# Token copies on two engines, carries in column tiles, a residual on VectorE and roots on ScalarE, in a fused adaLN block on eight cores

## The chip, the cores and the metric

The kernel runs on the 8 cores of one Trainium2 chip, each with one of eight sequences (512 tokens, 128 channels); the cores share nothing while they run. Its time is the device time of the slowest core, in microseconds (us).

## What is computed

For each sequence x, with scales and shifts from a small condition vector:

```python
h = layernorm(x) * (1 + ca) + sa
x = x + ga * gated_delta_attention(h)   # recurrence over 512 tokens, 16 heads of 8
h = layernorm(x) * (1 + cb) + sb
x = x + gb * ffn(h)                     # rmsnorm, softmax attention, rmsnorm,
                                        # shared expert and 2 of 8 experts
```

The recurrence keeps an 8x8 state S for each head: `S = a (S - b (S k) k^T) + b v k^T`, `o = S q`, and its output is projected with Wout. ga and gb are kept at least 0.25 from zero. The root-mean-square norm is `x * rsqrt(mean(x*x) + 1e-6) * w`, the layer norm's epsilon is 1e-5.

## The kernel before, in words

Each engine has a hand-written program; semaphores connect them, and every engine runs its own in order. PE is TensorE, DVE VectorE, ACT ScalarE, POOL GpSimd, SP the engine that issues most transfers. `link` on an engine means that the operation counts up a semaphore for which the engine then waits itself.

The stages: layer norm and projections (to about 21 us); the recurrence in 8 segments of 64 tokens, each in 8 chunks of 8 (to 71 us), computed as if each segment began with an empty state; the *carries*, which add what each segment inherits from the ones before; output projection, residual, second layer norm and first root-mean-square norm (to 93.6 us); softmax attention over 16 head pairs and halves, planned in a list `order` that all engines walk (to about 150 us); then the experts, with the two halves' work interleaved. The weights of the first experts are issued by SP when oT is written, and the second parts' spreads when the projections of attention are split; none of these waits for anything that the change moves except through oT and those projections.

The change touches the stretch of 72 to 93 us. In it, by line:

- L1517, PE: 16 transposes bring the outputs o16 to token rows in PSUM banks 2, 3, 0, 1, four to a bank; each bank counts up `s_t1`.
- L859, ACT (`by_token_out`): four copies move these banks (64 partitions, 512 elements, written with a stride of 8 elements) to tok16, and count up `s_tok`.
- L1524, PE: behind two copies each, two groups of 8 transposes make the carry factors (bank 6, copied to rT by ACT L864) and the segments' own outputs (bank 7).
- L1530, PE: seven transposes of the segment starts sx to banks 4 and 5; ACT L866 and DVE L1142 copy them to sbd, 128x128 block-diagonal matrices.
- L1540, PE: seven matmuls add `sbd[s-1]` times rT onto bank 7; ACT L868 copies it to oT.
- L1546, PE: two matmuls with the identity put x into banks 4 and 5, on which L1559 then accumulates the output projection. Every f32 matmul shows as two records; the transposes as one.
- L1154, L1157, DVE: statistics of the four token tiles, from PSUM, and their variances. ACT L873 copies the new x back to x_tok beside it.
- L1161, DVE: centring. L601 and L602, POOL (`root`): add epsilon, raise to -0.5. L1165, DVE: xf. L879, ACT: squares and their sums. L601 and L602 again: second root. L1169, DVE: xr.
- L1368, PE (`keep_warm`): four matmuls of 512 columns with no use for the result (the fills), once the variances are there. L1564: transposes of xr. ACT L883 and DVE L1172 copy them, half each, to hTf.
- L881, ACT: an exponential of no use, which loads that function's table ahead of attention.
- L1569, PE: the projections to queries and keys, the start of attention; L1551 those to values.

After it, L1585 places the pairs of heads, L1600 makes the scores, of which DVE L1210 takes the maxima, and L1606 hands these back, once a turn.

In the first stage, `by_head` (L1389) makes head-wise projections in column tiles: four matmuls of 32 columns each, at column positions 0, 32, 64 and 96, on 64 moving columns.

```python
for i, b, done in ((1, 6, 2), (0, 7, 4)):
    pe.wait_ge(s_tok, done)
...
pe.wait_ge(s_var2, NT)
keep_warm(WARM_NORM, bank(2), oT[:, :])
for tt in range(NT):
    pe.wait_ge(s_xr, tt + 1)
```

Of the kernel before, what the change touches and what calls it, by code (L numbers as in the profile page):

```python
# [8 lines left out]
ALU = mybir.AluOpType  # L9
ACT = mybir.ActivationFunctionType  # L10
# [3 lines left out]
P = 128  # L14


def adaln_block(nc, x, c, wmod, w_in, w_out, biases, w_attn, w_rout, norms, w_experts, out):
# [6 lines left out]
    T, D = x.shape  # L24
    H = (w_in.shape[1] - 3 * D) // 2
    DH = D // H
    NT = T // P
# [10 lines left out]
    L = T // NSEG  # L38
# [9 lines left out]
    WARM_NORM = 4  # L48
# [26 lines left out]
    with top:  # L75
        def sem(name):
            return top.enter_context(nc.semaphore(name))
# [4 lines left out]
        psum = top.enter_context(nc.psum_tensor("psum", [P, 8, 512], F32))  # L82

        def bank(i):
            return psum[:, i, :]


        x_tok = sb("x_tok", [P, NT, D])
# [94 lines left out]
        s_tok = sem("outputs_by_token")  # L183
# [146 lines left out]
        s_x1 = sem("x1_out")  # L330
# [232 lines left out]
        def _(pool):  # L563
# [33 lines left out]
            def root(s_from, value, src, small, dst, s_to):  # L597

                n = dst.shape[1]
                pool.wait_ge(s_from, value)  # L600
                link(pool.tensor_tensor(above[:, 0:n], src, eps_wide[:, small, 0:n], ALU.add))  # L601
                pool.tensor_tensor(dst, above[:, 0:n], minus_half[:, 0:n], ALU.pow).then_inc(s_to, 1)  # L602
# [91 lines left out]
            root(s_var2, NT, mv[:, :, 1], 0, rstd[:, :], s_rstd2)  # L694
            root(s_rms, NT, sums[:, :], 1, rstd_f[:, :], s_rmss)
# [59 lines left out]
        def _(act):  # L755
# [100 lines left out]
            def by_token_out(turn, g):  # L856
                act.wait_ge(s_t1, turn + 1)
                dst = tok16[:, g // 2, :, :, 4 * (g % 2):4 * (g % 2) + 4].rearrange("t s h r -> t r (s h)")
                act.activation(dst, psum[0:L, g, :].rearrange("t (r c) -> t r c", r=4), ACT.Copy).then_inc(s_tok, 1)  # L859

            for turn, g in enumerate((2, 3, 0, 1)):
                by_token_out(turn, g)
# [8 lines left out]
            for i in range(2):  # L871
                act.wait_ge(s_stats2, 2 * i + 2)
                act.activation(x_tok[:, 2 * i:2 * i + 2, :].rearrange("p t d -> p (t d)"), bank(4 + i)[:, 0:2 * D], ACT.Copy).then_inc(s_x1, 1)  # L873
            act.wait_ge(s_wf, 16 * NWF)
            act.activation(norm_w[:, :], norm_w[:, :], ACT.Copy, scale=float(D) ** 0.5).then_inc(s_normw, 1)
            act.wait_ge(s_normw, 1)
            for tt in range(NT):
                act.wait_ge(s_xf, tt + 1)
                act.activation(t512[:, tt, :], xf[:, tt, :], ACT.Square, accum_out=sums[:, tt:tt + 1]).then_inc(s_rms, 1)  # L879

# [113 lines left out]
        def _(dve):  # L994
# [145 lines left out]
            dve.sem_inc(s_gates, 1)  # L1140
            dve.wait_ge(s_sxT, 2)
# [7 lines left out]
            def row_of(j):  # L1149
                return rows[:, j, :].unsqueeze(1).broadcast_to([P, NT, D])  # L1150

            for tt in range(NT):
                dve.wait_ge(s_ao, tt // 2 * 2 + 2)
                dve.bn_stats(st6[:, tt, :], bank(4 + tt // 2)[:, tt % 2 * D:(tt % 2 + 1) * D]).then_inc(s_stats2, 1)  # L1154
# [4 lines left out]
            for tt in range(NT):  # L1159
                dve.wait_ge(s_x1, 1 + tt // 2)  # L1160
                dve.scalar_tensor_tensor(t512[:, tt, :], x_tok[:, tt, :], mv[:, tt, 0:1], rows[:, 2, :], ALU.subtract, ALU.mult).then_inc(s_centred, 1)  # L1161
            dve.wait_ge(s_centred, NT)
            dve.wait_ge(s_rstd2, 1)
# [3 lines left out]
            dve.wait_ge(s_rmss, 1)  # L1167
# [196 lines left out]
        def _(pe):  # L1364
# [156 lines left out]
            for i, b, done in ((1, 6, 2), (0, 7, 4)):  # L1521
                pe.wait_ge(s_tok, done)
                for s in range(NSEG):
                    last = pe.matmul(bank(b)[:, s * L:(s + 1) * L], tok16[:, i, s].rearrange("p h d -> p (h d)"), ident[0:L, 0:L],  # L1524
                                     is_transpose=True, start=(s == 0), stop=True, skip_group_check=True)
                last.then_inc(s_t2, 1)
# [8 lines left out]
            for s in range(1, NSEG):  # L1535
                if s == 1:
                    pe.wait_ge(s_sbd_act, 1)
                if s == 5:
                    pe.wait_ge(s_sbd_dve, 1)
                last = pe.matmul(bank(7)[:, s * L:(s + 1) * L], sbd[:, s - 1, :], rT[:, s * L:(s + 1) * L], start=False, stop=True, skip_group_check=True)  # L1540
            last.then_inc(s_op_all, 1)

            pe.wait_ge(s_sbd_act, 1)
            pe.wait_ge(s_sbd_dve, 1)
            for i in range(2):
                pe.matmul(bank(4 + i)[:, 0:2 * D], ident[:, :], x_tok[:, 2 * i:2 * i + 2, :].rearrange("p t d -> p (t d)"), start=True, stop=False, skip_group_check=True)  # L1546


            def by_token(b, lhsT, rhs, n=D):
                for tt in range(NT):  # L1550
                    last = pe.matmul(bank(b)[:, tt * n:(tt + 1) * n], lhsT[:, tt * P:(tt + 1) * P], rhs, start=(tt == 0), stop=True, skip_group_check=True)  # L1551
                return last
# [4 lines left out]
            for tt in range(NT):  # L1557
                dst = bank(4 + tt // 2)[:, tt % 2 * D:(tt % 2 + 1) * D]
                pe.matmul(dst, oT[:, tt * P:(tt + 1) * P], w_out_sb[:, :], start=False, stop=True, skip_group_check=True).then_inc(s_ao, 1)  # L1559
# [228 lines left out]
```

## Time and profile before

| | us |
|---|---|
| median of 3 runs | 225.7 |
| lowest, highest | 225.6, 227.39 |
| the profiled execution | 224.05 |
| its span, slowest core (core 0) | 222.3 |
| its spans over the cores | 217.0 to 222.3 |
| PE, PE loads, DVE, ACT, POOL busy on core 0 | 186.5, 125.8, 160.1, 118.6, 136.6 |

The span runs from the first to the last instruction of one core; the time of the execution holds also what lies around it. The profile gives, for each instruction, its start and duration, and what released an engine that waited. The granted clock is the share of TensorE's full clock that it was allowed, 1.0 for 2.4 GHz and 0.5 for 1.2 GHz.

### The profile page before, as it was taken

How to read it: one execution, taken by the hardware profiler on the slowest of the kernel's cores; microseconds unless marked ns; L12 is line 12 of the kernel's file. 1: busy time of each engine (PE TensorE's matmuls, PEld its weight loads, DVE VectorE, ACT ScalarE, POOL GpSimd, SP SyncE). 2: the span in 40 equal slices, each digit the busy share in tenths (PEclk: the TensorE clock that was granted, in tenths of full speed). 3: DMA queues.
4: the chain of work that ended last, by engine and by line, in shares of the span. 5: the costliest groups of instructions: out<-in, count | busy, mean ns of one | idle time of the engine just before them, and what ended most of it. 6: DMA issues, size and time to landing. Idle time of an engine off the chain costs nothing.

```text
span 222.3 us, 4632 instructions; the slowest of 8 cores (217.0 to 222.3 us)
## 1 busy us (share of the span) xinstructions
PE 186.5 (84%) x1693; PEld 125.8 (57%) x1693; DVE 160.1 (72%) x356; ACT 118.6 (53%) x235; POOL 136.6 (61%) x229
## 2 busy tenths in 40 slices
PE   7697697999998698875799797989889399599993
PEld 7575332447998585332234333433349399599992
DVE  6575889999598045389667787878945838958990
ACT  4682395011121721551678778786896457466760
POOL 7857979996990002231566758584872642667991
PEclk9999999999999955899669999999999859889998
DMA  3600000000000005007721122202204300024001
GB/s 87 129 6 3 6 1 0 0 0 3 0 0 3 0 0 142 0 1 134 152 71 25 49 71 73 54 22 70 74 4 116 73 3 0 0 78 115 1 1 47
DMA packets 9862, 8.98 MB, mean 40 GB/s; under 512 B 1360, under 2 KB 8432, under 8 KB 9840
## 3 DMA queue, kind: packets, MB, share of 16 engines
q1 hardware_dynamic: 9552, 8.56, 16.1%
q8 instruction: 13, 0.21, 0.4%
q10 hardware_dynamic: 288, 0.13, 0.2%
q14 instruction: 9, 0.07, 0.1%
HBM read 6.84 MB, written 0.28 MB: 32 GB/s over the span
## 4 chain that ended last, share of the span: by engine, by line
PE 39%; DVE 26%; POOL 19%; issue 7%; ACT 4%; DMA 2%; POOLq 0%; DVEq 0%; SPq 0%; ACTq 0%
DVE negm L1210 11%; POOL act_lo L730 6%; PE psum L1495 6%; POOL rojections_then_products L668 4%; PE psum L1600 4%; PE psum L1389 3%; PE psum L1368 3%; PE psum L1468 2%; POOL tb L648 2%; PE psum L1641 2%; PE psum L1670 2%; PE psum L1671 2%; PE psum L1672 2%; PE psum L1606 2%; ACT tb L859 2%
## 5 line engine op out<-in xcount | busy, mean ns | idle before, releaser
L1210 DVE TENSOR_REDUCE negm<-psum 128x1 f32<-128x512 f32 x64 | 40.8, 684 | 11.3 <-PE psum L1600 9.8
L730 POOL TENSOR_TENSOR act_lo<-parts,act_hi 128x256 fp32r<-128x256 f32 x36 | 28.8, 820 | 17.0 <-ACT act_hi L959 17.0
L910 ACT ACTIVATE ex<-psum 128x1024 f32<-128x1024 f32 x32 | 31.8, 1019 | 4.6 <-PE psum L1626 4.4
L1641 PE MATMUL psum<-ex,v_ext 128*32 128x256 f32 x256 | 21.5, 409 | 2.4 <-ACT ex L910 2.2
L1600 PE MATMUL psum<-ks,qs 64*128 64x512 bf16 x64 | 22.8, 404 | 0.9 <-DVE ks L1200 0.6
L1670 PE MATMUL psum<-h_hi,w_hi 128*128 128x256 f32 x72 | 22.2, 308 | 0.5 <-DVE parts L1312 0.4
L1312 DVE TENSOR_TENSOR parts<-psum,ex 128x256 f32<-128x256 f32 x36 | 14.9, 418 | 9.8 <-ACT ex L948 9.6
L959 ACT ACTIVATE act_hi<-parts 128x256 fp32r<-128x256 f32 x36 | 14.9, 415 | 12.8 <-DVE parts L1319 12.7
L1671 PE MATMUL psum<-h_hi,w_lo 128*128 128x256 f32 x72 | 21.5, 299 | 0.0
L1672 PE MATMUL psum<-h_lo,w_hi 128*128 128x256 f32 x72 | 21.5, 299 | 0.0
L725 POOL TENSOR_TENSOR w_lo<-w_raw,w_hi 128x384 fp32r<-128x384 f32 x18 | 17.9, 998 | 0.5 <-ACT w_hi L925 0.5
L1626 PE MATMUL psum<-qs,ks 64*128 64x256 bf16 x128 | 17.7, 285 | 0.4 <-POOL qs L719 0.4
L1458 PE MATMUL psum<-tb,ident 128*128 128x512 f32 x32 | 14.6, 599 | 2.0 <-DVE tb L1091 1.6
L1670 PEld LDWEIGHTS psum<-h_hi,w_hi 128*128 128x128 f32 x72 | 14.9, 206 | 1.3 <-issue 0.7
L948 ACT ACTIVATE ex<-psum 128x256 f32<-128x256 f32 x36 | 13.4, 373 | 4.1 <-PE psum L1672 4.0
L708 POOL CAST mpad<-negm 128x4 bf16<-128x4 f32 x16 | 3.2, 201 | 19.4 <-DVE negm L1210 19.4
L1672 PEld LDWEIGHTS psum<-h_lo,w_hi 128*128 128x128 f32 x72 | 15.0, 208 | 0.0
L1671 PEld LDWEIGHTS psum<-h_hi,w_lo 128*128 128x128 f32 x72 | 14.9, 207 | 0.0
L678 POOL TENSOR_TENSOR amp<-py,sh 128x1024 f32<-128x1024 f32 x5 | 12.6, 2559 | 1.7 <-ACT py L845 1.7
L1495 PE MATMUL psum<-amp,ident 128*128 128x128 f32 x112 | 12.8, 275 | 0.0
L1495 PEld LDWEIGHTS psum<-amp,ident 128*128 128x128 f32 x112 | 12.7, 192 | 0.1
L1600 PEld LDWEIGHTS psum<-ks,qs 64*128 64x128 bf16 x64 | 6.0, 96 | 11.1 <-issue 5.6
(282 smaller groups left out, 455.1 us busy)
## 6 DMA issues: line engine op xcount, KB each, us to landing
w_raw<-w_experts SPq DMA_DIRECT2D x9, 384.0 KB, 3.3
cb_first<-combine_rows SPq DMA_DIRECT2D x8, 128.0 KB, 3.5
ex<-combine_rows SPq DMA_DIRECT2D x8, 128.0 KB, 3.2
qs<-parts SPq DMA_DIRECT2D x6, 128.0 KB, 3.4
ks<-parts SPq DMA_DIRECT2D x6, 128.0 KB, 3.8
x_tok<-x SPq DMA_DIRECT2D x1, 256.0 KB, 3.1
wmod_sb<-wmod SPq DMA_DIRECT2D x1, 256.0 KB, 2.9
w_attn_sb<-w_attn SPq DMA_DIRECT2D x1, 256.0 KB, 4.0
```

What stands on the lines that cost most here:

```text
L725: pool.tensor_tensor(w_lo[:, e, piece], w_raw[:, e % 2, piece], w_hi[:, e, piece], ALU.subtract).then_inc(s_wlo, 1)
L730: pool.tensor_tensor(act_lo[:, u % NA, :], hid[:, u % NH, :], act_hi[:, u % NA, :], ALU.subtract).then_inc(s_alo, 1)
L910: act.activation(ex[:, n % NX], psum[:, 3 + 2 * (n % 2):5 + 2 * (n % 2), :], ACT.Exp, scale=SCALE).then_inc(s_ex, 1)
L959: act.activation(act_hi[:, u % NA, :], hid[:, u % NH, :], ACT.Copy).then_inc(s_ahi, 1)
L1210: dve.tensor_reduce(negm[:, w % 2, i // 2, i % 2:i % 2 + 1], ring_bank(u), AX, ALU.max, negate=True).then_inc(s_rel_dve, 1)
L1495: last = pe.matmul(bank(4 + f)[:, at:at + C * R], ident[:, :], oprod[:, n % NO, k].rearrange("p i r -> p (i r)"), start=False, stop=(k == ...
L1600: pe.matmul(dst, qs[own, p, tt * P:(tt + 1) * P], ks[own, p, :], start=True, stop=True, tile_position=(64 * g, 0)).then_inc(s_ring, 1)
L1626: last = pe.matmul(bank(3 + 2 * (n % 2) + g)[:, half_of(i)], ks[own, p, kt * P:(kt + 1) * P], qs[own, p, half_of(h)], start=True, stop=Tru ...
L1641: last = pe.matmul(bank(7)[at:at + 32, 0:HT], v_ext[:, 2 * j + i, 2 * p + g, :], ex[:, n % NX, g, half_of(i)], start=first, stop=final, ti ...
L1670: pe.matmul(dst, w_hi[:, e, columns], rhs_hi, start=start, stop=False, skip_group_check=True)
L1671: pe.matmul(dst, w_lo[:, e, columns], rhs_hi, start=False, stop=False, skip_group_check=True)
L1672: return pe.matmul(dst, w_hi[:, e, columns], rhs_lo, start=False, stop=stop, skip_group_check=True)
```

## The change

The four token copies are dealt out: ACT makes those of banks 2 and 0, DVE those of 3 and 1, and the transposes behind wait for one or two of each. The carries' matmuls are cut into four column tiles of 32. The matmuls that put x into PSUM are gone: the output projection goes to banks 0 to 3 from zero, DVE adds x to each tile as it comes and takes the statistics of the sum, and ACT copies nothing back. The two roots are taken by ACT (`Sqrt` with epsilon as bias), followed by a reciprocal on DVE, and leave POOL. The fills are two instead of four.

```diff
@@ -45,7 +45,7 @@
     WARM_SCORES = 1
-    WARM_NORM = 4
+    WARM_NORM = 2
     DECAY_MASK_AT = 1
@@ -691,8 +691,6 @@
             pool.wait_ge(s_wout, 1)
-            root(s_var2, NT, mv[:, :, 1], 0, rstd[:, :], s_rstd2)
-            root(s_rms, NT, sums[:, :], 1, rstd_f[:, :], s_rmss)
@@ -853,13 +851,12 @@
-            def by_token_out(turn, g):
+            def by_token(g):
+                return tok16[:, g // 2, :, :, 4 * (g % 2):4 * (g % 2) + 4].rearrange("t s h r -> t r (s h)"), psum[0:L, g, :].rearrange("t (r c) -> t r c", r=4)
+            for turn, g in ((0, 2), (2, 0)):
                 act.wait_ge(s_t1, turn + 1)
-                dst = tok16[:, g // 2, :, :, 4 * (g % 2):4 * (g % 2) + 4].rearrange("t s h r -> t r (s h)")
-                act.activation(dst, psum[0:L, g, :].rearrange("t (r c) -> t r c", r=4), ACT.Copy).then_inc(s_tok, 1)
-            for turn, g in enumerate((2, 3, 0, 1)):
-                by_token_out(turn, g)
+                act.activation(*by_token(g), ACT.Copy).then_inc(s_tok, 1)
             act.wait_ge(s_t2, 1)
@@ -868,15 +865,16 @@
-            for i in range(2):
-                act.wait_ge(s_stats2, 2 * i + 2)
-                act.activation(x_tok[:, 2 * i:2 * i + 2, :].rearrange("p t d -> p (t d)"), bank(4 + i)[:, 0:2 * D], ACT.Copy).then_inc(s_x1, 1)
             act.wait_ge(s_wf, 16 * NWF)
             act.wait_ge(s_normw, 1)
+            act.wait_ge(s_var2, NT)
+            act.activation(rstd[:, :], mv[:, :, 1], ACT.Sqrt, bias=eps_wide[:, 0, 0:1]).then_inc(s_rstd2, 1)
             for tt in range(NT):
                 act.activation(t512[:, tt, :], xf[:, tt, :], ACT.Square, accum_out=sums[:, tt:tt + 1]).then_inc(s_rms, 1)
+            act.wait_ge(s_rms, NT)
+            act.activation(rstd_f[:, :], sums[:, :], ACT.Sqrt, bias=eps_wide[:, 1, 0:1]).then_inc(s_rmss, 1)
@@ -1138,6 +1136,10 @@
             dve.sem_inc(s_gates, 1)
+            for turn, g in ((1, 3), (3, 1)):
+                dve.wait_ge(s_t1, turn + 1)
+                dve.tensor_copy(tok16[:, g // 2, :, :, 4 * (g % 2):4 * (g % 2) + 4].rearrange("t s h r -> t r (s h)"),
+                                psum[0:L, g, :].rearrange("t (r c) -> t r c", r=4)).then_inc(s_tok_dve, 1)
             dve.wait_ge(s_sxT, 2)
@@ -1146,25 +1148,27 @@
-            def row_of(j):
-                return rows[:, j, :].unsqueeze(1).broadcast_to([P, NT, D])
+            def inverse_root(s_from, dst):
+                dve.wait_ge(s_from, 1)
+                link(dve.reciprocal(dst[:, :], dst[:, :]))
             for tt in range(NT):
-                dve.wait_ge(s_ao, tt // 2 * 2 + 2)
-                dve.bn_stats(st6[:, tt, :], bank(4 + tt // 2)[:, tt % 2 * D:(tt % 2 + 1) * D]).then_inc(s_stats2, 1)
+                dve.wait_ge(s_ao, tt + 1)
+                link(dve.tensor_tensor(x_tok[:, tt, :], x_tok[:, tt, :], bank(tt)[:, 0:D], ALU.add))
+                dve.bn_stats(st6[:, tt, :], x_tok[:, tt, :]).then_inc(s_stats2, 1)
             dve.wait_ge(s_stats2, NT)
...
             for tt in range(NT):
-                dve.wait_ge(s_x1, 1 + tt // 2)
                 dve.scalar_tensor_tensor(t512[:, tt, :], x_tok[:, tt, :], mv[:, tt, 0:1], rows[:, 2, :], ALU.subtract, ALU.mult).then_inc(s_centred, 1)
             dve.wait_ge(s_centred, NT)
-            dve.wait_ge(s_rstd2, 1)
+            inverse_root(s_rstd2, rstd)
             for tt in range(NT):
             dve.wait_ge(s_xf, NT)
-            dve.wait_ge(s_rmss, 1)
+            inverse_root(s_rmss, rstd_f)
             for tt in range(NT):
@@ -1518,8 +1522,9 @@
             pe.wait_ge(s_mseg, 1)
-            for i, b, done in ((1, 6, 2), (0, 7, 4)):
+            for i, b, done in ((1, 6, 1), (0, 7, 2)):
                 pe.wait_ge(s_tok, done)
+                pe.wait_ge(s_tok_dve, done)
                 for s in range(NSEG):
@@ -1537,13 +1542,11 @@
                     pe.wait_ge(s_sbd_dve, 1)
-                last = pe.matmul(bank(7)[:, s * L:(s + 1) * L], sbd[:, s - 1, :], rT[:, s * L:(s + 1) * L], start=False, stop=True, skip_group_check=True)
+                for j in range(4):
+                    rows_j = slice(32 * j, 32 * j + 32)
+                    last = pe.matmul(bank(7)[rows_j, s * L:(s + 1) * L], sbd[:, s - 1, rows_j], rT[:, s * L:(s + 1) * L], start=False, stop=True,
+                                     tile_position=(0, 32 * j), skip_group_check=True)
             last.then_inc(s_op_all, 1)
-            pe.wait_ge(s_sbd_act, 1)
-            pe.wait_ge(s_sbd_dve, 1)
-            for i in range(2):
-                pe.matmul(bank(4 + i)[:, 0:2 * D], ident[:, :], x_tok[:, 2 * i:2 * i + 2, :].rearrange("p t d -> p (t d)"), start=True, stop=False, skip_group_check=True)
@@ -1555,8 +1558,8 @@
             for tt in range(NT):
-                dst = bank(4 + tt // 2)[:, tt % 2 * D:(tt % 2 + 1) * D]
-                pe.matmul(dst, oT[:, tt * P:(tt + 1) * P], w_out_sb[:, :], start=False, stop=True, skip_group_check=True).then_inc(s_ao, 1)
+                dst = bank(tt)[:, 0:D]
+                pe.matmul(dst, oT[:, tt * P:(tt + 1) * P], w_out_sb[:, :], start=True, stop=True, skip_group_check=True).then_inc(s_ao, 1)
             pe.wait_ge(s_var2, NT)
```

## Rows read from the trace of the kernel before

**Rows 1.** Cores: span and mean granted clock of the slowest and the fastest

```profile
core 0: 222.3 us, clock 0.927
core 1: 217.0 us, clock 0.962
```

**Rows 2.** The page's 40 slices of 5.56 us, TensorE's granted clock in tenths

```profile
PEclk9999999999999955899669999999999859889998
```

**Rows 3.** The chain of waits, core 0: start, duration, what (x records)

```profile
72.61 3.88 ACT tb L859 x4
...
76.54 0.76 PE psum L1524 x8
77.30 1.06 PE psum L1530 x4
...
79.12 3.22 PE psum L1540 x14
82.34 1.81 PE psum L1546 x4
84.16 1.72 PE psum L1559 x8
...
85.90 0.51 DVE st L1154 x2
...
86.86 5.59 PE psum L1368 x8
...
93.58 1.97 PE psum L1569 x4
```

**Rows 4.** Groups by form, core 0: count, then busy and mean ns of one

```profile
L859 ACT ACTIVATE tb<-psum 64x512 f32<-64x512 f32 x4 | 3.9, 1124 | 0.7 <-PE psum L1517 0.7
L1050 DVE TENSOR_TENSOR tb<-psum,rojections_then_products 128x448 f32<-128x448 f32 x1 | 1.0, 1032 | 0.2 <-DVE gm L1041 0.2
L797 ACT ACTIVATE rnorm<-ss 128x64 f32<-128x64 f32 x1 | 0.3, 256 | 0.5 <-DVEq L1056 0.5
L1287 DVE RECIPROCAL r<-r 128x2 f32<-128x2 f32 x2 | 0.3, 166 | 0.1
```

**Rows 5.** Timeline of DVE and ACT, core 0: start, duration, [idle before]

```profile
79.02 0.56 DVE L1142 COPY tb<-psum 128x384 f32<-128x384 f32 x1 [6.82 <-PE psum L1530]
...
86.85 1.14 DVE L1161 SCALAR_TENSOR_TENSOR t<-x_tok,mv,rows 128x128 f32<-128x128 f32 x4
88.46 1.14 DVE L1165 SCALAR_TENSOR_TENSOR xf<-t,rstd,rows 128x128 f32<-128x128 f32 x4 [0.47 <-POOL rstd L602]
91.65 0.88 DVE L1169 TENSOR_SCALAR xr<-xf,rstd_f 128x128 f32<-128x128 f32 x4 [2.05 <-POOL rstd_f L602]
...
82.38 0.60 ACT L868 ACTIVATE oT<-psum 128x512 f32<-128x512 f32 x1 [3.40 <-PE psum L1540]
...
90.20 1.28 ACT L881 ACT_TABLE_LOAD   x1
```

**Rows 6.** Timeline of PE on core 3 (L1530, L1540) and core 6 (L1569)

```profile
77.16 0.98 PE L1530 MATMUL psum<-ident,tb 128*128 128x128 f32 x7
78.59 2.69 PE L1540 MATMUL psum<-tb 128*128 128x64 f32 x14 [0.45 <-ACT tb L866]
...
92.49 3.52 PE L1569 MATMUL psum<-hTf,w_attn_sb 128*128 128x512 f32 x4 [0.67 <-DVE hTf L1172]
```

**Rows 7.** Timeline of PE, core 0, head-wise projections of the start

```profile
13.28 1.99 PE L1389 MATMUL psum<-hT,w_lane 128*32 128x64 f32 x128
```

**Rows 8.** Windows, core 6: busy of PE, loads, DVE, ACT, POOL; clock; DMA

```profile
92.00:97.00 5.00, 4.41 (x12) 2.37 (x12) 1.36 (x3) 1.55 (x3) 1.34 (x2) 0.66 0.00 0
```

**Rows 9.** The chain of waits, core 0: maxima handed back in attention

```profile
105.47 0.27 PE psum L1606 x2
...
108.63 0.37 PE psum L1606 x2
...
112.96 0.33 PE psum L1606 x2
```

More of the change, by code:

```diff
@@ L182, in adaln_block @@
         s_t1 = sem("outputs_transposed")
-        s_tok = sem("outputs_by_token")
+        s_tok = sem("outputs_by_token_act")
+        s_tok_dve = sem("outputs_by_token_dve")
         s_t2 = sem("outputs_transposed_again")
@@ L329, in adaln_block @@
         s_var2 = sem("ln2_variances")
-        s_x1 = sem("x1_out")
         s_centred = sem("x1_centred")
```

## The prediction

> **What bounds the kernel now.** I read the cores view first. The slowest core, core 0, needs 222.3 us at a mean granted clock of 0.927, the fastest, core 1, 217.0 us at 0.962 [rows 1]. So the time is the slowest core's, and each core has its own stretches of low clock. The profiled execution took 224.05 us: 1.7 us around its longest span. The median of three runs is 225.7 us, so I carry differences over to the median.
>
> Next the clock line of the page: TensorE is at full clock (2.4 GHz) up to slice 13 and at half (1.2 GHz) in slices 14 and 15, 77.8 to 88.9 us, and again in part of 105 to 117 us [rows 2]. Then the chain of waits across 72 to 96 us, where all edits lie. It is serial: four token copies on ScalarE, 3.88 us; the second batch of transposes; the transposes of the segment starts; the seven carry matmuls, 3.22 us; a wait for oT that is overrun by two matmuls that copy x into PSUM, 1.81 us; the output projection; statistics; fills; and the first projections of attention at 93.58 [rows 3]. No engine is full here; what counts is which hand-over comes last. After this stage attention needs its inputs at once, so a shift of the projections shifts the rest.
>
> **The change, part by part** (times of core 0).
>
> *Token copies on two engines.* Now ScalarE makes them one after another; its last ends at 76.49 and the second batch of transposes starts at 76.54 [rows 3]. Split, ScalarE makes two: 72.61 plus one step (3.88 less one whole copy of 1.12, over three: 0.92) plus 1.12 is 74.65 [rows 3, 4]. VectorE has been idle for 6.82 us when it starts at 79.02 [rows 5], that is since 72.2, so its two copies displace nothing. Their price isn't in the trace: 64 partitions, 512 elements, read from PSUM, written with a stride. Below: L1142 copies 384 elements without a stride in 0.56 us, some 0.69 for 512 [rows 5]. Above: L1050, whose writes are strided, takes 1.032 for 448, some 1.17 for 512 [rows 4]. I take 1.0, near L1050, since the stride nearly doubles ScalarE's copy too (1.12 [rows 4] beside 0.60 for oT [rows 5]). The second group of transposes is there at about 73.1, so VectorE ends at 74.1 and, its second copy directly behind, at 75.15. The batch starts at 75.2 rather than 76.54: gain 1.35 (1.75 with copies of 0.69, 1.05 with 1.17). The two ends differ because the slower engine decides.
>
> *Segment-start transposes.* From their start to the carries core 0 needs 1.82 us (77.30 to 79.12) [rows 3], as its clock fell there; on core 3, at full clock, 1.43 (77.16 to 78.59) [rows 6]. 1.35 us earlier they run ahead of the fall: gain 0.4 (0 to 0.4).
>
> *Carries in column tiles.* Seven f32 matmuls of 128 columns become 28 of 32 columns each, 56 records for 14. The head-wise projections of the start have that form: 128 records of 128x32 on 64 columns in 1.99 us [rows 7], 15.5 ns each, so 56 take 0.87 us at full clock. This stage is at half clock on core 0; the projections of attention took 1.97 us at full and 3.52 at half, a factor of 1.8 [rows 3, 6], so 1.6 us. Gain 3.22 less 1.6: 1.6, between 2.3 (full clock) and none (the loads still pass one by one).
>
> The Trainium skill, "TensorEngine Tiling (Array Packing)", section Instruction Overhead, gives about 60 cycles to each matmul however small it is. Read for the full clock, that would be 56 times 25 ns, 1.4 us as an estimate from that page, instead of 0.87; the trace's 15.5 ns don't agree with it for column tiles, so the row decides.
>
> *Residual by VectorE.* The copying matmuls go. The output projection then waits for oT alone: the end of the carries at 82.34, 0.04, the copy of 0.60, 0.14 to start (as the carries need at 79.12 behind their own copy), 83.12 rather than 84.16 [rows 3, 5]: gain 1.04. Core 0's queue loses nothing else. In return VectorE adds each tile and only then takes its statistics: 0.30 (the centring of L1161 takes 1.14 for four tiles of this size, a little less for being in SBUF), a wait for itself of 0.04, 0.26 for the statistics (0.51 for two) [rows 3, 5]; four tiles take 2.4 us, behind the first tile's matmul of 0.43 (a quarter of 1.72). That is 2.85 from the start of the projection to the last statistics, against 2.25 now (84.16 to 86.41): loss 0.6. Bounds: loss 0.3, if the add is no dearer than 0.22, and 0.8. ScalarE's two copies of x leave its queue, off the path.
>
> *Both roots on ScalarE.* First root: with the variances there VectorE starts to centre at 86.85, and xf starts at 88.46 behind GpSimd's add and power, 1.61 us. New: ScalarE's root of about 0.26 (L797) lies under VectorE's own four centring operations (86.85 to 87.99) [rows 4, 5]; behind them only the reciprocal of four columns, 0.17 (L1287), and two waits. xf starts 1.39 behind: gain 0.22. Second root: the last sum is there just ahead of ScalarE's table load at 90.20; xr starts at 91.65, 1.45 later [rows 5]. New: root 0.26, reciprocal 0.17, three hand-overs of about 0.03: 0.53. Gain 0.92. GpSimd's next work waits for the projections anyway. ScalarE's load of the exponential's table, 1.28 us, now stands behind the second root, with the dummy of 0.20 after it; it ends about 1.5 us behind the root, some 0.4 us after the two transposes that ScalarE's half of hTf needs. That half then ends with VectorE's, which needs all four. Cost 0 to 0.3, I take 0. Root, square and copy share the loaded table today: the exponential's load at 90.20 is the only one around [rows 5].
>
> *Half the fills.* Two instead of four, that is four records of 512 columns; at half clock 3.5 us, as four such records took on core 6 [rows 6]. They would start at 86.86 less the 3.8 us gained up to there, 83.1, and end at 86.6; xr starts at 86.7. They delay nothing, by little. The last transposes waited for the last xr, so I count no gain from the fills now either.
>
> Sum to the start of attention's projections: 1.35 + 0.4 + 1.6 + 1.04 - 0.6 + 0.22 + 0.92 = 4.9 us; they start at 88.7.
>
> **What the fills hide.** The eight records are the densest work between 77 and 93 us. On core 0 the clock came back in them (they run until 92.45, and slice 16, from 88.9 to 94.5, is at 0.8 in the mean, so two thirds of it at full clock) [rows 2, 3], just ahead of the projections. After the change this stretch has fewer long matmuls: x copies gone, carries shorter, fills halved. On core 6, whose clock fell again after its fills (0.66 in 92 to 97) [rows 8], the projections took 3.52 us [rows 6] against 1.97 [rows 3]: 1.55 us. With eight cores in different phases and the slowest deciding, I expect at least one slow core to run them at half clock. Net: 4.9 - 1.55 = 3.35 us. Forecast: 225.7 - 3.35 = 222.35, told as 222.4 us, 1.5% faster. Its own range is 221.5 to 223.2.
>
> The Trainium skill, "TensorE: Matmul & The Clock Gate", Part 1, says that the throttled state is the default and activity releases it. The trace agrees with the direction: the clock fell while ScalarE copied and TensorE idled, and rose in the fills.
>
> **The rivals.**
> A. The clock is up by the projections on the cores that count. For it: they are 4.9 us nearer to the dense work of before 72 us, and gaps shrink. Against it: transposes and small tiles lie between, and core 6 fell with all four fills. Then 225.7 - 4.9 = 220.8 us.
> B. A part doesn't do what it says: the column tiles load their weights as slowly as whole ones, so their 1.6 us stay away, or VectorE's copies cost the upper bound and the root wants a table of its own (0.3 and 1.28). For the first speaks that the 14 records are bound by loads; against it the 15.5 ns. 222.4 + 1.6 = 224.0 us.
> C. Slower: with half the fills nothing lifts the clock, and it stays at 1.2 GHz into attention. Price: of attention's turns at core 0 the one at full clock took 3.16 us (105.47 to 108.63), the next, at half, 4.33 [rows 9]; 0.27 us lost per us of low clock. The 3.35 us are gone after 12 us of it and 1% is lost after 21 us, counted from the end of the projections at about 92. At 25 us, until 117: 222.4 + 6.8 = 229.2 us. Against it: the projections are as dense as the fills that raised the clock, and the low stretch that starts in slice 19 is over by slice 21, within attention itself [rows 2].
>
> **How the numbers follow.** Forecast 0.5, A 0.25, B 0.12, C 0.04; 0.09 for later low stretches falling otherwise than now, as they already set cores 4 to 5 us apart [rows 1]. A measurement of this kernel tells about 1% from no change; that is 223.4 us here. Faster by over 1%: most of the forecast (0.44), all of A, a little of B, half of the rest: 0.75. Within 1%: 0.20. Slower: C and a sliver, 0.05. The range takes in A and its full-clock carries below, and B above: 219.8 to 224.6 us.
>
> **What would show it.** Second batch of transposes 1.3 us earlier relative to the first copy; the carries' records below 1.7 us; the output projection 0.8 us behind the last carry with no matmul between; VectorE's add and statistics pairs 0.6 us apart; no new table load; xr 0.55 us behind the last square; the projections near 88.7 on core 0, some cores at 2.0 and some at 3.5 us for them. Wrong would be: projections later than 90.5, a copy on VectorE over 1.2 us, carries near 3 us, or a clock still low beyond 100 us.

## The result, and the profile after

The changed kernel took 220.18 us (median of 4 runs, 220.0 to 221.69) against 226.35 us for the kernel before beside it: a ratio of 0.9726, 95% interval 0.9665 to 0.9786. Repeated later, in six runs of the third group below, it was 0.9823 (0.9771 to 0.9874), 221.33 us against 225.34. So it is faster by 4.0 to 6.2 us where 3.35 were forecast. Some executions of every kernel are slow ones, in which half of the cores show a lower clock and longer spans; the ratios leave them out, and the profiled execution of the changed kernel counts as one (217.4 us in the median over cores 0 to 3, 215.0 over cores 4 to 7), while that of the third group doesn't and shows the same distances.

The page of the changed kernel, its clock line over the same 40 slices, here of 5.46 us [rows 2]:

```profile
PEclk9999999999999995599599999999999969799997
```

The low stretch begins one slice later, at 81.9 us. The chain of waits of core 0, again the slowest of the profiled cores; its stretch begins 1.26 us later than before (the first transposes at 73.18 instead of 71.92), so distances count, not times [rows 3]:

```profile
73.18 1.10 PE psum L1521 x8
...
74.31 2.04 DVE tb L1141 x2
...
76.48 0.68 PE psum L1529 x8
77.17 0.93 PE psum L1535 x7
...
78.12 0.56 DVE tb L1144
...
80.53 0.24 DVE rows L1147
...
80.90 0.30 DVE x_tok L1158
...
82.77 0.31 DVE st L1159
...
83.10 0.39 DVE mv L1162 x4
...
85.28 1.29 ACT t L875 x8
...
86.60 0.31 ACT rstd_f L877
...
87.22 0.30 DVE xr L1173
...
87.56 1.13 PE psum L1567 x4
...
89.34 3.62 PE psum L1572 x4
```

The token copies that the chain waits for are VectorE's now, two in 2.04 us. The carries don't stand in the chain any more: it goes through VectorE's copy, its small operations on the gates, and the adds and statistics of the residual, 80.90 to 83.08. The fills are gone from it too. And the projections of attention, 1.97 us before, take 3.62. TensorE's timeline on the same core shows the middle, with the idle time ahead of each in brackets:

```profile
77.10 0.99 PE L1535 MATMUL psum<-ident,tb 128*128 128x128 f32 x7
78.54 0.99 PE L1547 MATMUL psum<-tb 128*32 128x64 f32 x56 [0.45 <-ACT tb L863]
80.23 1.16 PE L1562 MATMUL psum<-w_out_sb,oT 128*128 128x128 f32 x8 [0.71 <-ACT oT L865]
83.53 3.78 PE L1372 MATMUL psum<-oT,ident 128*128 128x512 f32 x4 [2.14 <-DVE mv L1162]
87.56 1.12 PE L1567 MATMUL psum<-ident,xr 128*128 128x128 f32 x4 [0.25 <-DVE xr L1173]
89.34 3.61 PE L1572 MATMUL psum<-hTf,w_attn_sb 128*128 128x512 f32 x4 [0.67 <-DVE hTf L1176]
```

The carries take 0.99 us, the output projection 1.16 (1.72 before): both at full clock. TensorE then idles 2.14 us for the variances, and the fills find the clock at half. The windows view says so (the clock is the last but two): full up to 82 us, half over the fills and the projections.

```profile
77.00:82.00 5.00, 3.23 (x74) 2.60 (x72) 3.39 (x15) 1.29 (x3) 0.00 (x0) 1.00 0.10 17
82.00:87.00 5.00, 3.47 (x4) 1.17 (x4) 3.83 (x18) 1.97 (x11) 0.00 (x0) 0.54 0.39 141
87.00:92.00 5.00, 4.08 (x8) 1.90 (x8) 1.53 (x6) 2.34 (x4) 0.00 (x0) 0.50 0.01 3
```

All cores tell more than one. The table is from TensorE's timelines, in us behind a core's first transposes of the outputs; "projections slow" counts cores that needed 2.8 us or more for them instead of 1.96, and a core counts for the carries when all or part of them ran at half clock.

| kernel | carries start | output projection | fills start | transposes of xr | first placement (mean) | carries at half clock | projections slow |
|---|---|---|---|---|---|---|---|
| before | 6.7 to 7.2 | 11.0 to 12.0 | 13.9 to 14.9 | 19.2 to 20.4 | 25.0 to 26.7 (25.6) | 8 of 8 | 1 of 8 |
| changed | 5.35 | 7.04 | 10.34 | 14.4 | 20.4 to 22.5 (21.3) | 1 of 8 | 3 of 8 |
| changed, third group | 5.35 | 7.04 | 10.34 | 14.4 | 20.4 to 22.4 (21.0) | 1 of 8 | 2 of 8 |

(For the changed kernel the one core with slow carries, at +7.8, +11.2 and +15.3, stands outside the single figures.) The stretch became 4.3 us shorter in the mean. From the first placement to the end of the span the cores need 119.9 to 124.4 us before (123.0 in the mean) and 119.8 to 125.4 after (122.7): the gain is made in this stretch and kept.

### The profile page after: what moved, and what is told of

Same layout as the page of the kernel before. It is cut to its first block, busy times and chain, and to the rows that moved or that the text cites. A ratio compares the mean times of both kernels' runs of the same rounds, so it can differ in the third digit from the quotient of the medians.

```text
span 218.3 us, 4701 instructions; the slowest of 8 cores (213.7 to 218.3 us)
## 1 busy us (share of the span) xinstructions
PE 182.6 (84%) x1727; PEld 121.6 (56%) x1727; DVE 163.3 (75%) x364; ACT 116.4 (53%) x233; POOL 133.8 (61%) x225
## 4 chain that ended last, share of the span: by engine, by line
PE 33%; DVE 32%; POOL 15%; DMA 7%; issue 7%; ACT 4%; DVEq 0%; POOLq 0%; SPq 0%; ACTq 0%
DVE negm L1214 11%; POOL act_lo L728 6%; PE psum L1499 6%; POOL rojections_then_products L668 4%; PE psum L1603 4%; PE psum L1393 3%; PE psum L1472 2%; POOL tb L648 2%; DMA ex<-combine_rows 2%; PE psum L1644 2%; DMA wmod_sb<-wmod 2%; DVE parts L1323 2%; DMA cb_first<-combine_rows 2%; PE psum L1609 2%; DVE psum L1077 2%
## 5 line engine op out<-in xcount | busy, mean ns | idle before, releaser
L728 POOL TENSOR_TENSOR act_lo<-parts,act_hi 128x256 fp32r<-128x256 f32 x36 | 28.2, 806 | 16.6 <-ACT act_hi L957 16.6
L1644 PE MATMUL psum<-ex,v_ext 128*32 128x256 f32 x256 | 21.0, 401 | 2.6 <-ACT ex L908 2.5
L1674 PE MATMUL psum<-h_hi,w_lo 128*128 128x256 f32 x72 | 21.0, 292 | 0.0
L1675 PE MATMUL psum<-h_lo,w_hi 128*128 128x256 f32 x72 | 21.0, 291 | 0.0
L706 POOL CAST mpad<-negm 128x4 bf16<-128x4 f32 x16 | 3.2, 202 | 19.4 <-DVE negm L1214 19.4
L1675 PEld LDWEIGHTS psum<-h_lo,w_hi 128*128 128x128 f32 x72 | 14.4, 200 | 0.0
L697 POOL COPY parts<-parts 128x1024 bf16<-128x1024 bf16 x2 | 2.1, 1040 | 18.5 <-ACT parts L885 18.5
L1499 PEld LDWEIGHTS psum<-amp,ident 128*128 128x128 f32 x112 | 12.7, 192 | 0.1
```

Source lines behind the costliest of these rows:

```text
L728: pool.tensor_tensor(act_lo[:, u % NA, :], hid[:, u % NH, :], act_hi[:, u % NA, :], ALU.subtract).then_inc(s_alo, 1)
L1499: last = pe.matmul(bank(4 + f)[:, at:at + C * R], ident[:, :], oprod[:, n % NO, k].rearrange("p i r -> p (i r)"), start=False, stop=(k == ...
L1644: last = pe.matmul(bank(7)[at:at + 32, 0:HT], v_ext[:, 2 * j + i, 2 * p + g, :], ex[:, n % NX, g, half_of(i)], start=first, stop=final, ti ...
L1674: pe.matmul(dst, w_lo[:, e, columns], rhs_hi, start=False, stop=False, skip_group_check=True)
L1675: return pe.matmul(dst, w_hi[:, e, columns], rhs_lo, start=False, stop=stop, skip_group_check=True)
```

## The experiments

Each ran beside the kernel before. They ran in three groups of four, the third on another chip than the first two, each with its own runs of the kernel before (medians 224.5, 226.0 and 225.3 us), so ratios of different groups are compared with care; the distances of the timelines, on cores with the same clock, repeat to 0.03 us from group to group and carry the argument.

**First group: the fills, and VectorE's small operations.** The changed kernel with `WARM_NORM = 4`:

> The changed kernel with four fills instead of two. My theory (the clock low at attention's projections is the price of halved fills; in the changed kernel's trace three cores, the slowest among them, ran these projections in 3.6 to 3.75 us instead of 1.96): with eight records from about 82.0 the clock is up at the projections on every core, all at 1.96 us. But xr is ready at about 86.3 now and the fills end at 86.9 to 88.9 while the clock is low, so the transposes of xr wait for them, 0.5 to 2.5 us. First transposes of the outputs to the first placement: 21 to 22.5 us on all cores (20.4 and 22.1 to 22.5 in the changed kernel). Ratio to before 0.970 to 0.980. Rival (the fills don't matter to the clock): some cores still have slow projections, and the fills only add their wait: ratio 0.980 or more.

Ratio 0.9841 (0.9789 to 0.9893). The projections took 1.96 us on all eight cores; on seven the fills held up the transposes of xr, at +15.3 to +16.9 instead of +14.4, and the first placement came at +21.1 to +22.6 there. Both halves of the theory hold in the trace; the ratio is above its range of 0.970 to 0.980, where the rival had it.

The same with `WARM_NORM = 0`:

> The changed kernel with no fills at all. My theory: nothing dense lies between the output projection and the projections of attention, so the clock falls on every core by about 85 and all cores run the projections at half clock, 3.5 to 3.75 us; the stretch from the first transposes of the outputs to the first placement is 22.0 to 22.5 us on all eight cores, and attention's first turns may be slow too. Ratio to before 0.975 to 0.985. Rival (two fills already do nothing for the clock): the same split as in the changed kernel, some cores 1.96 and some 3.6 us, ratio 0.973 as there.

Ratio 0.9855 (0.9792 to 0.9918). All eight cores ran the projections slowly, 3.44 to 3.75 us, with the first placement at +22.0 to +23.2. So two fills do lift the clock, on most cores. They are worth 1.1 to 1.4 us in this stretch (first placement at a mean of +22.4 against +21.3 and +21.0), which the ratios can't tell from nothing. Attention's first turns were not slow: the clock was full again by 94 us on all cores.

The kernel before with two fills, nothing else changed:

> The kernel before with the fills alone halved. My theory: there the chain waits for xr (91.65 to 93.58 is 1.93 us) and not for the fills, so nothing is gained where the clock stays up; on cores 0, 3 and 4, whose clock came back only within the fills at 88.7 to 90.7, the projections now run at half clock for 1.55 us more. Ratio to before 1.000 to 1.010. Rival (the fills held up the transposes, and halving them is a part of the gain): 0.995 or less, with the projections starting earlier relative to xr than 1.93 us.

Ratio 1.0143 (1.0093 to 1.0193): slower, and by more than I gave it. Not only the cores whose clock came back late lost, but all eight: projections of 3.23 to 3.75 us, first placement at a mean of +27.3 instead of +25.6. That is 1.7 us; another 1.6 us in the mean lie behind the first placement (124.6 us to the end of the span instead of 123.0) and aren't explained. TensorE on core 3:

```profile
86.01 1.98 PE L1368 MATMUL psum<-oT,ident 128*128 128x512 f32 x4 [1.00 <-DVE mv L1157]
91.13 0.92 PE L1564 MATMUL psum<-ident,xr 128*128 128x128 f32 x4 [3.14 <-DVE xr L1169]
92.72 3.75 PE L1569 MATMUL psum<-hTf,w_attn_sb 128*128 128x512 f32 x4 [0.67 <-DVE hTf L1172]
```

The two fills ran at full clock, here and on six others. Behind them TensorE idles 3.14 us, and the projections find half clock: 1.00 over 87 to 92 us on this core, 0.50 over 92 to 97. On core 5 the fills ran at half clock (3.78 us) and left 1.34 us, and its projections were slow too (3.23). From the start of the fills to the projections core 3 needs 6.71 us here and 6.70 with four fills, so the fills had held up nothing. This part of the change alone costs 3.2 us (1.43% of 224.5); it pays only together with the others.

VectorE's operations on the gates moved ahead of its wait for the segment starts:

```diff
+            guarded(rows[:, 3, :], g_sign[:, :])
...
             dve.wait_ge(s_sxT, 2)
...
-            guarded(rows[:, 3, :], g_sign[:, :])
```

> The changed kernel with VectorE's ten small operations on the gates and rows (L1132 to L1147, 78.60 to 80.76 on core 0) moved ahead of its wait for the segment starts, into its idle 1.78 us. In the changed kernel the first add of the residual starts at 80.90, behind them, though the first tile of the output projection was there at about 80.6. My theory: the add starts 0.3 us earlier, and its copy of the segment starts, ready at 78.12, is up to 0.4 us late but still ahead of the fifth carry: 0.2 to 0.3 us less up to the projections, ratio to before 0.970 to 0.973. Rival: the late copy delays the carries by as much: no gain.

The rival holds: ratio 0.9828 (0.976 to 0.9896), the fills start at +10.32 instead of +10.34. The first add comes 0.53 us behind the output projection instead of 0.67, but the late copy stretched the carries to 1.10 us and the projection started 0.12 later. That the chain went through these operations on core 0 meant only that they ended 0.14 us behind the next cause, the arrival of the first tile, and moving them cost 0.12 elsewhere.

**Second group: one part undone at a time.** Four copies on ScalarE again (`for turn, g in ((0, 2), (1, 3), (2, 0), (3, 1))`, none on VectorE):

> The changed kernel with all four token copies on ScalarE again. In the changed kernel the segment-start transposes begin 3.90 us behind the first transposes, in the kernel before 5.26: 1.35 us. My theory now (the bigger part of the surprise is the clock: the shorter, denser stretch keeps it up past the carries): the segment-start transposes are at +5.26 again, the clock falls at 77 to 80 us, inside or ahead of the carries, on most cores, so that carries and output projection take up to 1.72 and 2.07 instead of 0.99 and 1.16; the statistics are done 1.35 to 3.0 us later than +10.34. Ratio to before 0.985 to 0.995. Rival (parts only add up): +11.7 on all cores, carries at 0.99 us, ratio 0.980 to 0.985.

Ratio 0.9804 (0.9742 to 0.9867). The segment-start transposes were at +5.26 again on all cores: 1.35 us. And the clock: six of eight cores ran the carries at half clock, 1.72 us, against one of eight; the fills started at +11.7 on the two others and at +12.4 to +12.7 on these six, 2.0 to 2.3 us later than in the changed kernel. This part gives its own 1.35 us and, on most cores, some 0.7 to 1.0 us of clock besides; of that the cores get some back, as on these six the projections took 1.96 us. The first placement came at +22.9 in the mean, 1.6 to 1.9 us later than in the changed kernel. The measured ratio lies below the theory's range and in the rival's, 0.980 to 0.985, though the traces contradict the rival's +11.7 on all cores; it doesn't settle more.

The carries whole again (the seven matmuls of L1540):

> The changed kernel with the seven carry matmuls whole again. My theory: at full clock the 14 records need about half of the 3.22 us of before, 1.6 us, against 0.99 tiled: 0.6 us and nothing else; the output projection starts at about +7.7 instead of +7.04. So tiling was worth 0.6 and not the 1.6 of my sum, which priced it at half clock. Ratio to before 0.978 to 0.988. Rival (tiling itself saves over 1.5 us at any clock): the projection starts later than +8.5.

Ratio 0.9852 (0.9784 to 0.9919). On all cores the projection started at +7.77, by 0.73 later. Core 3:

```profile
76.98 1.75 PE L1545 MATMUL psum<-tb 128*128 128x64 f32 x14 [0.45 <-ACT tb L863]
79.41 1.16 PE L1559 MATMUL psum<-w_out_sb,oT 128*128 128x128 f32 x8 [0.69 <-ACT oT L865]
```

At full clock whole carries take 1.75 us, tiled ones 0.99. The ratio lies in its range; four of eight cores ran the projections slowly (3.45 to 3.68 us).

The residual on TensorE again, as before the change, with all other parts:

```diff
+            for i in range(2):
+                pe.matmul(bank(4 + i)[:, 0:2 * D], ident[:, :], x_tok[:, 2 * i:2 * i + 2, :]...)
...
-                link(dve.tensor_tensor(x_tok[:, tt, :], x_tok[:, tt, :], bank(tt)[:, 0:D], ALU.add))
-                dve.bn_stats(st6[:, tt, :], x_tok[:, tt, :]).then_inc(s_stats2, 1)
+                dve.bn_stats(st6[:, tt, :], bank(4 + tt // 2)[:, tt % 2 * D:(tt % 2 + 1) * D]).then_inc(s_stats2, 1)
```

> The changed kernel with x put into PSUM by TensorE again, the statistics from PSUM and x copied back by ScalarE. My sum counted this edit as a gain of 0.4 at half clock (1.04 less 0.6). At full clock the two copying matmuls need about 0.9 us, and TensorE idles 0.71 us there anyway while oT is copied, so they cost 0.2; statistics follow their tiles faster: 2.3 to 2.5 us from the start of the output projection to the fills instead of 3.30. My theory: the fills start at +9.6 to +9.9 instead of +10.34, so undoing this edit makes the kernel faster, by 0.5 us, and TensorE is denser. Ratio to before as the changed kernel's or 0.002 to 0.005 below it. Rival (the edit is a gain at any clock, as the sum had it): the fills start later than +10.34.

Ratio 0.9746 (0.967 to 0.9822). Seven cores started the fills at +9.28 instead of +10.34: undoing the edit gains 1.06 us up to the fills, twice what I expected. The ratios, 0.9746 here and 0.9726 and 0.9823 for the changed kernel, can't show it. TensorE, VectorE and ScalarE on core 3:

```profile
77.24 0.99 PE L1551 MATMUL psum<-tb 128*32 128x64 f32 x56 [0.45 <-ACT tb L864]
78.16 1.13 PE L1558 MATMUL psum<-x_tok,ident 128*128 128x256 f32 x4
79.13 1.05 PE L1571 MATMUL psum<-w_out_sb,oT 128*128 128x128 f32 x8
81.18 1.98 PE L1376 MATMUL psum<-oT,ident 128*128 128x512 f32 x4 [1.00 <-DVE mv L1165]
...
79.77 0.94 DVE L1162 BATCH_NORM_STATS2 st<-psum 128x6 f32<-128x128 f32 x4 [0.31 <-PE psum L1571]
...
78.29 0.60 ACT L866 ACTIVATE oT<-psum 128x512 f32<-128x512 f32 x1 [1.19 <-PE psum L1551]
```

The copying matmuls lie beside ScalarE's copy of oT and delay the projection by 0.19 us (+7.23 for +7.04); from there to the fills it is 2.05 us instead of 3.30, since the four statistics take 0.94 us in a row and no add stands among them. But four of the eight cores ran attention's projections slowly (2.8 to 3.75 us): their clock fell at 85.5 to 87.9 us, at the end of the 2.04 us that TensorE idled between the fills and xr or up to 2.6 us behind it.

The roots on GpSimd again:

> The changed kernel with both roots on GpSimd again. Theory: from the start of the fills to the first transpose of xr 5.1 us on cores where the fills don't hold them up (as 5.12 in the kernel before), against 4.02 now: 1.1 us, all of it passed on to the projections; more of them may run at half clock, as the idle time behind the fills grows. Ratio to before 0.005 to 0.012 above the changed kernel's. Rival (ScalarE's table load, which now stands behind the second root, gives part of it back): the projections start less than 0.9 us later than now.

Ratio 0.9857 (0.9802 to 0.9912). From the fills to the transposes of xr 5.13 us instead of 4.02, 1.11, and all eight cores ran the projections slowly (3.11 to 3.75 us). The roots give 1.1 us, and shorten the idle time behind the fills (1.35 to 1.86 us here, 0.25 to 0.74 in the changed kernel). The ratio is 0.003 above the changed kernel's of the third group and 0.013 above that of its first runs, on either side of the range.

**Third group: can the clock be held?** The changed kernel as it is:

> The changed kernel as it is, beside the three others on the same chip. Ratio to before 0.972 to 0.982, as on the two other chips; some cores with attention's projections at 1.96 us and a first placement 20.4 us behind the first transposes, others at 3.6 to 3.75 us and 22.1 to 22.5.

Ratio 0.9823 (0.9771 to 0.9874), at the upper end of the range; six cores at 1.96 us, two at 3.54 and 3.75. Its slowest core isn't one of the two:

```profile
core 4: 217.8 us, clock 0.937
...
core 6: 216.1 us, clock 0.953
core 7: 213.4 us, clock 0.976
```

The two are slow in different ways. On core 6, as on cores 0, 1 and 4 of the first trace, the clock fell ahead of the fills, which ran at half clock (3.78 us) and didn't bring it back in time. On core 7 the fills ran at full clock and it fell behind them:

```profile
82.16 1.98 PE L1372 MATMUL psum<-oT,ident 128*128 128x512 f32 x4 [2.14 <-DVE mv L1162]
86.18 0.92 PE L1567 MATMUL psum<-ident,xr 128*128 128x128 f32 x4 [2.04 <-DVE xr L1173]
87.77 3.54 PE L1572 MATMUL psum<-hTf,w_attn_sb 128*128 128x512 f32 x4 [0.67 <-DVE hTf L1176]
```

The residual on TensorE with four fills, and with three:

> The changed kernel with x put into PSUM by TensorE again and with four fills. With two fills this had the fills at +9.28 instead of +10.34, and half of its cores still ran the projections slowly, the clock falling at 85 to 88, behind the fills. My theory: at full clock four fills end at +12.9, ahead of xr at +13.3, so they cost nothing, and they hold the clock over the projections: first placement at +19.4 on nearly all cores. Ratio 0.004 to 0.010 below the changed kernel's, 0.965 to 0.970. Rival (what counts is not the fills, the slow cores are those of another phase): the same share of slow projections as with two fills, ratio as for the changed kernel.

> As pe_fills4 with three fills. My theory: the fills end at +12.0, 1.3 us ahead of the first transpose of xr; fewer cores with slow projections than with two, more than with four; ratio between those of the changed kernel and of pe_fills4.

Ratios 0.9728 (0.9671 to 0.9785) and 0.9745 (0.9701 to 0.9789), medians 218.44 and 219.41 us beside 221.33 for the changed kernel. All sixteen cores ran the projections in 1.96 us. Core 4 with four fills:

```profile
81.17 3.70 PE L1376 MATMUL psum<-oT,ident 128*128 128x512 f32 x8 [1.00 <-DVE mv L1165]
85.19 0.92 PE L1576 MATMUL psum<-ident,xr 128*128 128x128 f32 x4 [0.32 <-DVE xr L1177]
86.77 1.95 PE L1581 MATMUL psum<-hTf,w_attn_sb 128*128 128x512 f32 x4 [0.67 <-DVE hTf L1180]
```

The fills end 0.32 us ahead of the first transpose of xr, and even on the three cores whose clock was low at 77 to 81 us they held nothing up, as it was full again when they began. First placement: +19.4 to +19.6 on five cores, +20.9 to +21.0 on three. With three fills it was +19.4 to +19.6 on seven cores and +21.0 on one. Three fills do as well as four: the ratio with three lies between the others, as I expected, but by less than the noise, and no core was slow with either. The ratio with four is above its range of 0.965 to 0.970, though 0.0095 below the changed kernel's as expected. Both versions have lower medians than the changed kernel on this chip; their intervals against the kernel before still meet its interval at the edge. Compared directly, the means are 218.9 and 219.3 us against 221.0, that is 2.1 and 1.7 us less, with standard errors of 0.7 and 0.6.

Two more fills in the idle time ahead of the variances, residual on VectorE:

```diff
+            keep_warm(WARM_NORM, bank(4), oT[:, :])
             pe.wait_ge(s_var2, NT)
-            keep_warm(WARM_NORM, bank(2), oT[:, :])
+            keep_warm(WARM_NORM, bank(4), oT[:, :])
```

> The changed kernel (residual on VectorE, fills at +10.34) with two more fills directly behind the output projection, in the 2.14 us for which TensorE there waits for the variances. They fill idle time and delay nothing at full clock: the other two still start at +10.34. My theory (the clock falls at 81 to 83 on account of that idle stretch): on most cores it isn't low between 80 and 90 us, the projections take 1.96 us and the first placement comes at +20.4. Ratio 0.002 to 0.006 below the changed kernel's. Rival (the fall comes from the transposes ahead of the carries, so that work behind them is too late): it falls at 81 to 83 as before, and the ratio is the changed kernel's.

Ratio 0.9777 (0.9741 to 0.9813). Half of the theory: the fall at 81 to 83 us was gone on the seven cores that had full clock up to there, so it does come from this idle time. But on three of them the clock fell at 87.5 to 89.1 instead, behind the fills and early in the projections, which took 3.28 to 3.51 us. The ratio is 0.005 below the changed kernel's, as expected, and not clear of noise.

## Why the prediction was right or wrong

*Token copies*: forecast a gain of 1.35 with 1.0 us for each copy on VectorE; measured 1.32 to 1.36, and 2.02 to 2.04 us for two. Right, and the choice between the ends of the bound (0.69, 1.17) was rightly made by the row with a strided write. What I missed is what the earlier hand-over does to the clock (below).

*Segment-start transposes*: 0.4 on core 0; measured 0.45 there. Right, and next to nothing on the cores that had 1.43 already.

*Carries in column tiles*: this step failed. "This stage is at half clock on core 0" was taken over from the kernel before, though the step ahead of it had just moved the stage 1.75 us forward, and I had used that very shift for the transposes. The clock, which fell at 77 to 80 us before, fell at 81 to 83 on seven of eight cores. The start-up row's 15.5 ns held nearly (0.99 us for 56 records, 0.87 forecast for full clock). The estimate of 1.4 us from the Trainium skill, "TensorEngine Tiling (Array Packing)", section Instruction Overhead, isn't borne out by these 0.99 us. Tiling alone is worth 0.73 us at full clock, not 1.6; the 1.6 is about what it is worth at half clock, 3.22 whole and 1.72 tiled. From the first transposes to the output projection it was 11.0 to 12.0 us before and is 7.04 now. Less 1.35 for the copies, 0.73 for tiling and 0.19 for the copying matmuls, 1.7 to 2.7 us are left, which I put down to the clock. The experiment with the copies undone ties 0.7 to 1.1 of them to the copies: with them on one engine, six of eight cores started the projection at +9.1 to +9.5, two at +8.4.

*Residual by VectorE*: this step failed too, with the opposite sign: forecast a gain of 0.44 (1.04 less 0.6), measured a loss of 1.06. The 1.04 belonged to copying matmuls at half clock; at full clock 0.19 is left. The 0.6 were too low, though the new path was forecast to the hundredth: 2.85 us from the start of the projection to the last statistic, 80.23 to 83.08 measured. Two small errors cancel in it (the first add starts 0.67 us behind the projection, not 0.43; the pairs take 0.52 a tile, not 0.60). What it replaces was priced on core 0 at half clock, 2.25 us; with a fast projection it is 1.58 (79.13 to 80.71 in the experiment), so the loss is 1.27. The errors of carries and residual share one cause, and that they nearly cancel is luck: from the carries' start to the fills the sum had a gain of 2.04 us, measured were 2.2 on core 3 and 2.75 on core 0. To the projections 4.9 us were forecast, and 4.7 on core 3, 5.5 on core 0 and 4.8 in the mean were measured.

*Roots*: 1.14 forecast, 1.11 measured; xr starts 0.65 us behind the last square instead of 0.53. No new table load stands in the trace; ScalarE's part of hTf ended within 0.5 us of the transposes, as expected.

*Half the fills*: that they delay nothing holds, in both kernels. This term failed in its size. Slow projections were seen on the slowest core of the first trace (3.61 us on core 0), but it is only 0.6 us slower than core 3 (218.3 and 217.7 us), whose projections took 1.95; in the third group the slowest core, core 4, ran them in 1.96 us. So the 1.55 us charged in full cost the time 0.6 at most in one profiled execution and nothing in the other: three cores of eight and two of eight paid it, and the time is the slowest of eight cores that differ by 5 us for other causes. Rival A falls as an account of all cores, but for the core that counts it held in the second trace, and its 4.9 us lie between the measured 4.0 and 6.2, while the forecast's 3.35 lie below both. In the mean over cores the stretch gained 4.3 to 4.6 us, which agrees with the 4.0 of the third group. The 6.2 of the first runs aren't explained by this stretch alone; which executions meet a slow core later on stays open. Rival B fell: the column tiles gave their gain, a copy on VectorE took about 1.0 us and no table load was added. Rival C's long low stretch wasn't seen.

So the chain of hand-overs was read rightly as a whole, with two terms at the wrong clock whose errors nearly cancel, and that the clock takes something back at attention's projections was right too. The size is 0.7 to 2.8 us short; charging the last term in full accounts for 1.55 of it, and the rest of the 6.2 stays open.

## What to carry to other kernels

When an edit moves a stage, price the next stage at the clock that it will have in its new place; with a throttled TensorE, an edit's sign can hang on it, as that of the residual did. Take edits out one by one afterwards: a change that is faster as a whole hid one part that costs 1 us up to the fills. In these runs filler work paid in the wait that precedes dense work, as long as it wasn't longer than that wait; four fills were too long in the changed kernel, where the clock was low as they began, and just right with the residual on TensorE, where it was full. Measure it together with the edits that move or shorten the wait.

## What the runs showed of the hardware

- Idle time between the fills and xr, and slow projections, where the fills ran at full clock: with the residual on TensorE, four fills left about 0.3 us and three about 1.2, and no core of eight was slow; two left 2.04 us, and four were. In the kernel before with two fills it was 3.14 us on seven cores, and all seven were.
- That idle time doesn't decide alone. In the changed kernel three cores with 0.25 us of it were slow, as two fills had run at half clock throughout; with the roots on GpSimd it was 1.35 to 1.86 us and all eight were slow, and there the clock had fallen ahead of the fills or fell in their first 0.6 us.
- Column tiles of 32 columns and whole matmuls of the same f32 work: 0.99 and 1.75 us at full clock, 1.72 and 3.22 at half.
- Cores that run the same program enter the stretch at 71.1 to 75.4 us. It wasn't looked into.
